# The first stage by quarters of x with column means from TensorE, and the pooled query products behind the first keys and queries

## The diff under test

x is loaded in quarters. TensorE takes each quarter's patch means straight from the images, DVE adds columns by fours for the pooling alone, and centring, squares and division also go by quarters. The second half's patches are normed partly on DVE. Three weights (keys, queries, values of head 0) are loaded ahead of the 16 pooled ones; their places in `ORDER` and so the slots freed keep the old order, with the pooled ones first. TensorE makes the first two products of the first keys and queries, then all pooled ones, then the third products. The x beside the windows is copied from x on ScalarE, not loaded; the taps are loaded by ScalarE's queue.

```diff
-ORDER = [("wqk_w", k) for k in range(QKW)]
+QK_FIRST = 0
+ORDER = [("wqk_w", k) for k in range(QKW)] + [(w, 0) for w in ("w_k", "w_q", "w_v")]
+
+LOADED_FIRST = [ORDER.index((w, 0)) for w in ("w_k", "w_q", "w_v")]
+LOADED_FIRST += [n for n in range(len(ORDER)) if n not in LOADED_FIRST]
 for _h in range(H):
     _wv = [("wv_w", _h * PER_HEAD + k) for k in range(PER_HEAD)]
     _a, _b = (0, 0) if _h in (0, H - 1) else (BEFORE_Q, BEFORE_Q + BEFORE_V)
-    ORDER += [("w_k", _h)] + _wv[:_a] + [("w_q", _h)] + _wv[_a:_b] + [("w_v", _h)] + _wv[_b:]
+    if _h == 0:
+        ORDER += _wv
+    else:
+        ORDER += [("w_k", _h)] + _wv[:_a] + [("w_q", _h)] + _wv[_a:_b] + [("w_v", _h)] + _wv[_b:]
...
-        B_MEAN, B_VAR, B_POOL, B_PL = 7, (6, 0), 5, 4
+        B_MEAN, B_VAR, B_POOL, B_PL = (7, 3, 5, 4), (6, 0), 1, 4
...
-            for v in range(2):
-                sp.dma_start(taps_in[0:C, v, :].rearrange("p (w k) -> p w k", w=3), a["wc"][v]).then_inc(s_taps, 16)
-            for n in range(2):
-                sp.dma_start(x_sb[:, n * WS:(n + 1) * WS, :], a["x"][:, n * WS:(n + 1) * WS, :]).then_inc(s_x[n], 16)
+            for q in range(4):
+                sp.dma_start(x_sb[:, q * 2 * PS:(q + 1) * 2 * PS, :], a["x"][:, q * 2 * PS:(q + 1) * 2 * PS, :]).then_inc(s_x[q], 16)
+            for n in LOADED_FIRST[:3]:
+                ring_load(n)
             sp.dma_start(consts[:, :], a["consts"]).then_inc(s_const, 16)
-            for n in range(PLACE["wv_w", WVW - 1] + 1):
+            for n in LOADED_FIRST[3:]:
                 ring_load(n)
-                if n == 3 * QKW:
-                    sp.dma_start(x_out[0:64, :, :], a["x_out"]).then_inc(s_xout, 16)
+            for n in range(len(LOADED_FIRST), PLACE["wv_w", WVW - 1] + 1):
+                ring_load(n)
             for n in range(WOW):
...
+            def column_means(q):
+
+                pe.wait_ge(s_x[q], 16)
+                o = tokens(banks[B_MEAN[q]][:, 0:2 * XB])
+                for f in range(PS):
+                    ins = mm(o, mean_w[:, :], patch_column(x_sb, f)[:, 2 * q:2 * q + 2, :], start=f == 0, stop=f == PS - 1)
+                ins.then_inc(s_mean, 1)
+
+            pe.wait_ge(s_meanw, 1)
+            column_means(0)
+            column_means(1)
+
             pe.wait_ge(s_spreadw, 1)
             pe.wait_ge(s_taps, 32)
             even, odd = [spread_w[0:C, e, :] for e in range(2)]
@@ -659,27 +680,16 @@
                              start=k == 0, stop=k == len(groups) - 1)
             ins.then_inc(s_tpe, 1)
 
-            pe.wait_ge(s_meanw, 1)
-            pe.wait_ge(s_sum4, 2)
-            for e in range(2):
-                sums = sum4[:, :, :].rearrange("p (j e) r -> p j e r", e=2)[:, :, e, :]
-                ins = mm(tokens(banks[B_MEAN][:, :]), mean_w[:, :], sums, start=e == 0, stop=e == 1)
-            ins.then_inc(s_mean, 1)
-
-            pe.wait_ge(s_poolw, 1)
-            ov = banks[B_POOL][:, 0:8 * WT].rearrange("p (q m b) -> p q m b", m=2, b=BL)
-            for yr in range(4):
-                sums = sum4[:, :, :].rearrange("p q (m y b) -> p q m y b", m=2, b=BL)[:, :, :, yr, :]
-                ins = mm(ov, pool_w[:, (yr + 3) % 4, :], sums, start=yr == 0, stop=yr == 3)
-            ins.then_inc(s_pooled, 1)
-
-            pe.wait_ge(s_plq, 1)
-            mm(banks[B_PL][:, 0:WT], mean_w[:, :], pl_sum[:, :], start=True, stop=True).then_inc(s_plv, 1)
-            def project(o, which, h, tok):
+            column_means(2)
+            column_means(3)
+
+            def project(o, which, h, tok, products=range(3)):
 
                 n, slot, hi = split_slot(which, h)
-                pe.wait_ge(s_hi, n + 1)
-                for k, (w, t) in enumerate(((hi[:, :], fl_hi), (ring_lo[:, slot, :], fl_hi), (hi[:, :], fl_lo))):
+                for k in products:
+                    w, t = ((hi[:, :], fl_hi), (ring_lo[:, slot, :], fl_hi), (hi[:, :], fl_lo))[k]
+                    if k == 0:
...
-                ins.then_inc(s_used, 1)
-
-            def project_k(h):
+                if k == 2:
+                    ins.then_inc(s_used, 1)
+
+            def project_k(h, products=range(3)):
                 if h == 0:
-                    pe.wait_ge(s_fl, 2 * PS)
+                    pe.wait_ge(s_fl, 2 * PS - PS // 2)
+                    pe.wait_ge(s_flv, 1)
                 else:
                     pe.wait_ge(s_kc, h)
-                project(banks[B_K][:, :], "w_k", h, slice(0, GT))
-
-            def project_q(h):
+                project(banks[B_K][:, :], "w_k", h, slice(0, GT), products)
...
-            def window_qk(first):
-
-
-                if first == 0:
+            def window_qk(first, end):
+
+
+                if first == QK_FIRST:
                     pe.wait_ge(s_pln, 1)
-                for k in range(first, first + PS):
+                for k in range(first, end):
...
+            def pooled():
+
+                pe.wait_ge(s_poolw, 1)
+                pe.wait_ge(s_sum, 4)
+                pe.wait_ge(s_tcp, 1)
+                ov = banks[B_POOL][:, 0:8 * WT].rearrange("p (q m b) -> p q m b", m=2, b=BL)
+                for yr in range(4):
+                    sums = sum4[:, :, :].rearrange("p q (m y b) -> p q m y b", m=2, b=BL)[:, :, :, yr, :]
+                    ins = mm(ov, pool_w[:, (yr + 3) % 4, :], sums, start=yr == 0, stop=yr == 3)
+                ins.then_inc(s_pooled, 1)
+
             for n in range(2):
-                pe.wait_ge(s_sqr, n + 1)
+                pe.wait_ge(s_sqr, 2 * (n + 1))
                 for f in range(PS):
                     ins = mm(banks[B_VAR[n]][:, 0:4 * XB].rearrange("p (x r) -> p x r", x=4), mean_w[:, :],
                              patch_column(sq, f)[:, 4 * n:4 * n + 4, :], start=f == 0, stop=f == PS - 1)
                 ins.then_inc(s_var, 1)
-            for qk in range(2):
-                window_qk(qk * QKW // 2)
+                if n == 0:
+                    pooled()
+            pe.wait_ge(s_plq, 1)
+            pe.wait_ge(s_meanc, 4)
+            mm(banks[B_PL][:, 0:WT], mean_w[:, :], pl_sum[:, :], start=True, stop=True).then_inc(s_plv, 1)
...
-                project_k(h)
-                if 0 < h < H - 1:
-                    window_projections(BEFORE_Q)
-                project_q(h)
-                if 0 < h < H - 1:
-                    window_projections(BEFORE_V)
+                if h == 0:
+                    project_k(h, (0, 1))
+                    project_q(h, (0, 1))
+                    window_qk(QK_FIRST, QKW)
+                    project_k(h, (2,))
+                    project_q(h, (2,))
+                else:
+                    project_k(h)
+                    if h < H - 1:
+                        window_projections(BEFORE_Q)
+                    project_q(h)
+                    if h < H - 1:
+                        window_projections(BEFORE_V)
...
+            def squares(q):
+                at = slice(q * 2 * PS, (q + 1) * 2 * PS)
+                act.wait_ge(s_cent, q + 1)
+                af(sq[:, at, :], xc[:, at, :], ACT.Square).then_inc(s_sqr, 1)
+                af(mean_s[:, q * 2 * XB:(q + 1) * 2 * XB], banks[B_MEAN[q]][:, 0:2 * XB], ACT.Copy).then_inc(s_meanc, 1)
+
+            squares(0)
+            squares(1)
...
+            def pair_sum(dst, src, q, n):
+
+                d = dst[:, q * n:(q + 1) * n, :]
+                sv = src[:, 2 * q * n:2 * (q + 1) * n, :].rearrange("p (c e) r -> p c e r", e=2)
+                return v.tensor_tensor(out=d, in0=sv[:, :, 0, :], in1=sv[:, :, 1, :], op=ALU.add)
...
+            for q in range(4):
+                dve.wait_ge(s_x[q], 16)
+                done(pair_sum(sum2, x_sb, q, PS))
+                pair_sum(sum4, sum2, q, PS // 2).then_inc(s_sum, 1)
+                dve.wait_ge(s_mean, q + 1)
+                v.tensor_tensor(out=quarter(xc, q), in0=quarter(x_sb, q), in1=per_patch(banks[B_MEAN[q]], 0),
+                                op=ALU.subtract).then_inc(s_cent, 1)
...
+            def divide(n):
+
+                dve.wait_ge(s_sqr, 2 * (n + 1))
+                for q in range(2 * n, 2 * n + 2):
+                    v.tensor_tensor(out=quarter(xc, q), in0=quarter(xc, q), in1=per_patch(rstd, q * 2 * XB), op=ALU.mult).then_inc(s_div, 1)
+
+            def reciprocals(n):
+                half = slice(n * 4 * XB, (n + 1) * 4 * XB)
+                dve.wait_ge(s_std, n + 1)
+                done(v.reciprocal(rstd[:, half], rstd[:, half]))
+
+            reciprocals(0)
...
+            divide(1)
+            dve.wait_ge(s_div, 4)
+            for f in range(PS // 2, PS):
+                ins = v.tensor_scalar(normed(fl_hi, 1, f), unnormed(1, f).rearrange("p x (k b) -> p x k b", b=BL),
+                                      consts[:, PNG + f:PNG + f + 1], consts[:, PNB + f:PNB + f + 1], ALU.mult, ALU.add)
+            ins.then_inc(s_flv, 1)
+
+            def split_low(which, h):
+
+                n, slot, hi = split_slot(which, h)
+                dve.wait_ge(s_hi, n + 1)
```

(4 more changed lines are left out.)

## The program it belongs to

```python
# x: (32, 16, 64, 64); windows of 32x32, patches of 8x8, 8 heads; fp32
xf = x.reshape(b, C, WN, PPW, PS, WN, PPW, PS).transpose(...).reshape(b, NWIN, NPAT, PD)
fl = _ln(xf, pn_g, pn_b)                    # layer norm over each patch (PD = 1024)
pw = _attn(fl, Wqk_p, PDH)                  # q, k = split(fl @ Wqk_p), softmax of q k
pv = _heads(fl @ Wv_p)
pf = einsum(pw, pv) + _dwconv(pv, conv_p_w, conv_p_b, PPW)
pf = _merge(pf) @ Wout_p
pooled = x.reshape(b, C, 16, 4, 16, 4).mean((3, 5))
pl = pooled in windows, (b, NWIN, PLD)
ww = _attn(_ln(pl, pln_g, pln_b), Wqk_w, WDH)   # window attention from pooled features
wfeat = einsum(diag_scaled, _heads(pf))
wv = _heads(_ln(xw, wn_g, wn_b) @ Wv_w)     # xw: x in windows, WD = 16384
wf = einsum(nds, wv) + _dwconv(wv, conv_w_w, conv_w_b, WN)
out = wfeat + _merge(wf) @ Wout_w + x
out = out + conv2(relu(conv1(out)))         # 3x3, 16 channels
```

## Baseline

| | before |
|---|---|
| time, median of 3 (lowest to highest) | 447.12 us (445.31 to 454.94) |
| span of the profiled execution | 442.8 us, clock 0.882 |
| PE / DVE / ACT busy | 386.9 / 228.1 / 143.9 us |
| DMA moved | 138.32 MB, mean 312 GB/s |
| first keys' matmul starts | 46.48 us |
| first load issued (taps) / first of x | 0.82 / 1.73 us |
| x beside the windows, one load | 256 KB |
| loads that need no slot freed | x 2 x 1024 KB, constants 155 KB, 19 x 512 KB: 12.2 MB |

### One profiled run, no edit

The page is one execution under the profiler, slowest core; times in us unless marked ns, Lnnn a source line. Parts: engine busy times, 40 slices in busy tenths (PEclk is TensorE's granted clock), DMA queues, the critical chain, the costliest instruction groups (busy, mean ns, idle before and its releaser), DMA issues.

```text
span 442.8 us, 7910 instructions; the slowest of 8 cores (440.7 to 442.8 us)
## 1 busy us (share of the span) xinstructions
PE 386.9 (87%) x3222; PEld 272.3 (61%) x3222; DVE 228.1 (52%) x501; ACT 143.9 (33%) x415; POOL 43.5 (10%) x84
## 2 busy tenths in 40 slices
PE   5569599999999999999999989748867959978986
PEld 4256396776785876776867658446843835845552
DVE  1588836915907609339185382975163071352331
ACT  3137806114205113132151323325153242442222
POOL 7700000000000000000000001600320020004000
PEclk9969878888888888889999989959888997998999
DMA  7999999999999999999999999999999999999911
GB/s 186 327 346 335 314 322 309 334 333 329 327 326 340 335 329 305 343 340 340 295 346 343 334 295 346 333 345 332 314 341 337 332 342 314 343 337 329 323 61 33
DMA packets 35428, 138.32 MB, mean 312 GB/s; under 512 B 4016, under 2 KB 4704, under 8 KB 34624
## 3 DMA queue, kind: packets, MB, share of 16 engines
q1 hardware_dynamic: 35120, 137.13, 94.0%
q0 software_dynamic: 272, 0.69, 0.4%
HBM read 136.75 MB, written 1.05 MB: 311 GB/s over the span
## 4 chain that ended last, share of the span: by engine, by line
PE 67%; DVE 19%; DMA 10%; ACT 3%; issue 1%; SPq 0%; DVEq 0%; ACTq 0%
PE pb L688 25%; PE pb L748 11%; PE pb L859 7%; PE pb L901 5%; PE pb L871 4%; DMA ring<-in_w_k 4%; DVE acc L1270 4%; DMA out_ring<-in_wout_w 4%; PE pb L912 2%; DVE y_sb L1367 2%; PE pb L719 2%; DMA x_sb<-in_x 2%; DVE sum L1170 2%; PE pb L739 2%; PE pb L896 1%; PE pb L793 1%
## 5 line engine op out<-in xcount | busy, mean ns | idle before, releaser
L748 PE MATMUL pb<-ring,xs 128*32 128x256 f32 x1024 | 72.3, 420 | 0.0
L1270 DVE SCALAR_TENSOR_TENSOR acc<-vT,consts,acc 128x528 f32<-128x528 f32 (+1 forms) x64 | 56.6, 884 | 1.7
L1258 DVE TENSOR_REDUCE st<-pb 80x4 f32<-80x512 f32 x8 | 5.5, 686 | 86.4 <-PE pb L719 86.4
L688 PE MATMUL pb<-fl_hi,w_hi 128*128 128x512 f32 (+1 forms) x176 | 45.8, 407 | 2.7 <-ACT fl_hi L991 2.4
L748 PEld LDWEIGHTS pb<-ring,xs 128*32 128x32 f32 x1024 | 30.7, 116 | 25.7 <-issue 6.4
L688 PE MATMUL pb<-fl_hi,ring_lo 128*128 128x512 f32 (+1 forms) x192 | 46.2, 387 | 0.0
L688 PE MATMUL pb<-fl_lo,w_hi 128*128 128x512 f32 (+1 forms) x176 | 42.6, 389 | 3.3 <-DVE fl_lo L1242 3.3
L688 PEld LDWEIGHTS pb<-fl_hi,w_hi 128*128 128x128 f32 x176 | 33.0, 210 | 16.7 <-issue 8.4
L871 PE MATMUL pb<-out_ring,wfT 128*32 128x320 f32 x512 | 40.9, 445 | 2.7 <-DMA out_ring<-in_wout_w 2.7
L688 PEld LDWEIGHTS pb<-fl_hi,ring_lo 128*128 128x128 f32 x192 | 37.2, 208 | 5.4
L688 PEld LDWEIGHTS pb<-fl_lo,w_hi 128*128 128x128 f32 x176 | 33.8, 206 | 8.8 <-DVE fl_lo L1242 3.8
(11 more groups left out here) (202 smaller groups left out, 562.1 us busy)
## 6 DMA issues: line engine op xcount, KB each, us to landing
ring<-in_wv_w SPq DMA_DIRECT2D x128, 512.0 KB, 16.2
out_ring<-in_wout_w SPq DMA_DIRECT2D x64, 640.0 KB, 18.4
ring<-in_wqk_w SPq DMA_DIRECT2D x16, 512.0 KB, 18.3
ring<-in_w_k SPq DMA_DIRECT2D x8, 512.0 KB, 14.6
ring<-in_w_q SPq DMA_DIRECT2D x8, 512.0 KB, 13.9
ring<-in_w_v SPq DMA_DIRECT2D x8, 512.0 KB, 12.1
out_p<-in_wout_p SPq DMA_DIRECT2D x4, 1024.0 KB, 16.1
x_sb<-in_x SPq DMA_DIRECT2D x2, 1024.0 KB, 8.7
```

The lines of the kernel that those rows point to most:

```text
L688: ins = mm(o, w[:, f * D:f * D + D], t[:, f, :].rearrange("p (g t) -> p g t", t=GT)[:, :, tok], start=k == 0 and f == 0, stop=k == 2 and f ...
L748: ins = mm(banks[B_WV][WT * j:WT * j + WT, 0:256], xs[:, q % (2 * PER_HEAD), :], w[:, 256 * j:256 * j + 256], start=q == 0, stop=q == WVW - 1)
L1270: done(v.scalar_tensor_tensor(out=fo, in0=fi, scalar=consts[:, DWP + t:DWP + t + 1], in1=fo, op0=ALU.mult, op1=ALU.add))
```

## Timing with the edit

The edit cost 1.6% of the run time.

The changed kernel takes 453.8 us (452.14 to 462.6, 4 runs) against 446.51 us before: a ratio of 1.0161, 95% interval 1.0124 to 1.0197, or 7.2 us more.

A forecast was written before the change was run, and what follows sets the result against it. TensorE and the weight loads were taken to bound the kernel. About 9 us of idle DMA, less 0.9, 0.8 and 1 to 2 us, left 5 to 6 us over 446.51: 452 us, range 445 to 459.

The forecast's parts named there:

- Two things run at their limit, TensorE and the loads: After the first stage: TensorE busy through 80 to 110 us, and the DMA engines at a share of 1.01 there.
- No slack to catch up: Opposing case: the weight stream has slack against TensorE, catches up before the last head, and the kernel takes about 442 us.
- The first keys start at about 41.5: End of the first stage: head 0's key products start at about 41.5 us instead of 46.48.
- TensorE's terms: First stage from about 5.5 us: means 9.75, taps 5, variances 9.75, pooling 3 us, ending near 33 us.
- The chain from there to the keys: After TensorE's first-stage work: deviation, reciprocal, division and patches of the second half need some 8 us more.
- The idle stretch, "about 9 us": Weight loads: issued bytes are moved by 41 us, the first slot frees near 49.5, so DMA stands about 9 us.
- No gain on TensorE: After the first keys: 7.51 us of pooled query products now follow them, so the values' product starts near 61.5, as before.
- The terms set against the idle stretch: Savings taken off about 9 us of idle DMA: 0.9 us, 0.8 us and 1 to 2 us, net 5 to 6 later.
- The earlier start of x: Start of the loads: DMA begins 0.9 us earlier, taken off the idle stretch.
- The fuller queue: At 66 to 77 us, where the rate fell to 309 GB/s, loads are in hand: saves 1 to 2 us.
- The bytes not loaded: Loads of x: 256 KB fewer, saving 0.8 us.

## Afterwards

### Why the forecast of a small loss held, and which of its steps did not

The forecast was 452 us, a loss of 5 to 6 us from a stretch without loads; measured were 453.8 us and a loss of 7.2. The mechanism was right. That the size came out so close is in part luck, as several of its terms missed.

**The main cause, as forecast.** The kernel is bound by its stream of weights, and the change stops that stream. The ring that the weights are loaded into has 19 slots, and it gets its first free slot from the first pooled product. The change put 8.9 us of key and query products ahead of it on the slowest core (37.38 to 46.28 us), and the loads in hand ran out at about 40 us. DMA idled 8.7 us in the mean of the cores between 40 and 60 us. With the pooled products put back ahead of all key and query products, and the new first stage kept, the kernel took 445.62 us and DMA did not idle. With that order and the twentieth load held back, it took 455.58 us. With the kernel before, and nothing but the twentieth load held back, DMA idled 10.2 us and the time rose by 11.3 us; held longer, 16.7 us idle cost 17.1 us. So the stopped loads are enough to make the loss, and neither the new first stage nor TensorE's new order is needed for it.

**"Two things run at their limit, TensorE and the loads": only the loads do in every trace.** The row behind it, TensorE busy for all of 80 to 110 us, came from an execution in which it was granted a clock of 0.81. At 0.97 over 80 to 200 us TensorE had time over: in the kernel with the pooled products put back in front, it was busy for 112.75 of these 120 us and waited for weights, at 445.62 us.

**No slack to catch up: right.** A stream with slack would have shown the earlier first stage, at about 442 us. From 80 to 420 us the DMA share is 1.00 before and after, at 331 and 329 GB/s. The Trainium skill (HBM Reference, Specifications) gives about 358 GB/s per core when both cores of a domain stream; the trace stays some 8% under that, and the measured rate is the one to plan with.

**"The first keys start at about 41.5": missed by 4.1 us.** They start at 37.38 (38.9 in the mean of the cores). TensorE's terms were oversized: the variances took 7.24 us (twice 3.62) and not 9.75, the means 8.98 (5.14 + 3.84) and not 9.75, the taps 3.1 and not 5, the pooling 1.89 and not 3. For the variances the granted clock is the reason that the rows show: their 9.75 us before ran in a stretch whose clock fell to 0.66, and after, TensorE's windows from 10 to 28 us have 1.00. It does not explain the others, as the old taps, means and pooling show 1.00 too (3.4 to 6, 16.4 to 20 and 20 to 22.8 us). What the rows show beside them is that TensorE had stood still shortly before: for 3.49 us ahead of the old taps and 7.45 us ahead of the old means, which the pooling follows. Of the new means, the first half came after 6.28 us without work and took 5.14 us, the second, as large and without a gap ahead of it, 3.84. No run isolates this. From the kernel before, two rows of its timeline and one window:

```profile
16.47 3.75 PE L666 MATMUL pb<-sum,mean_w 128*128 128x512 f32 x4 [7.45 <-DVE sum L1170]
...
20.02 2.82 PE L673 MATMUL pb<-sum,pool_w 128*128 128x256 f32 x8
```

```profile
28.00:34.00 6.00, 6.00 (x20) 4.90 (x19) 3.74 (x11) 2.38 (x2) 0.00 (x0) 0.66 1.01 357
```

The last variance ended at 26.7 us and not 33. The chain from there to the keys (deviation, reciprocal, division, patches) was undersized: 10.7 us, not 8.

**The idle stretch, "about 9 us": right in size, by errors that cancel.** It was set between the loads running out at 41 us and a first free slot at 49.5. The slot came free at 47.7 us in the mean of the cores, as the keys started earlier; the products ahead of it took 8.1 us there (8.9 on the slowest core), 8 in the forecast. The loads ran out earlier as well: on four cores DMA idled for 0.8 to 1.0 us before 40 us already, and the mean idle time is 9.1 us from 34 to 60 us.

**"No gain on TensorE": wrong, and without effect.** The first values' product starts at 56.45 us, 5.3 us before the 61.76 of the old kernel on their slowest cores (57.2 and 60.6, so 3.4 us, in the means of the cores). Part of that may be the clock: the old kernel's profiled execution had 0.73 from 50 to 60 us, the new one's 1.00, both as means of the cores. TensorE then stood with 0.00 us busy from 70 to 75 us, until the second head's keys landed at 78.1 us (issued at 58.78, 19.36 us under way). With the pooled products put back in front they landed at 71.5 us (53.75 + 17.77). What the first stage won was turned into waiting for weights.

**The terms set against the idle stretch: two of three mis-sized, one of them taken off wrongly.** The earlier start of x was put at 0.9 us and taken off an idle stretch whose start, 41 us, came from the old kernel's rates. It should not have been: loads that start earlier also run out earlier, and when the first slot comes free stays the same. Off the measured idle time it has to be taken, with what it measured. By 34 us the cores had moved 10.06 MB in the mean, and 9.91 before (296 and 292 GB/s), which is 0.4 us at 331 GB/s. The fuller queue was put at 1 to 2 us, from 309 GB/s before on the slowest core at 66 to 77 us; the mean of the cores there was 328 GB/s. From 60 to 80 us it was 333 GB/s after and 327 before, which is 0.4 us. The bytes not loaded stay at 0.8 us: 138.07 MB were moved, not 138.32. Idle 9.1, less 0.4, 0.4 and 0.8, gives 7.5 us, against 7.2 measured.

**Left open.** The slowest core's span grew by 10.0 us (442.8 to 452.8), while the mean of the eight spans grew by 7.2 (441.9 to 449.0), and in two further executions of the changed kernel that mean was 446.9 and 447.9. Two of the three slowest cores took 79 us to issue the last 36 output weights, the other six 73.5 to 77.5. No run isolates that.

### What to carry to other kernels

When DMA shows a share of 1.00 from start to end, ask of every reordering which instruction frees the first buffer, and compare its time with the time at which the loads in hand run out; here 8 to 9 us of other work in front of it cost 7 us at the end. Work that frees slots goes first even if its result is needed late. An earlier first stage wins little in such a kernel unless it also starts the loads earlier or spares bytes: with the order put back, the whole new stage was worth 1.3 us (interval 0.2 to 2.4), about what the earlier loads (0.4 us) and the spared bytes (0.8 us) give by themselves.

### What the runs showed of the chip beyond the forecast

A higher granted clock of TensorE bought no time here. The profiled execution of the kernel before ran at 0.81 from 80 to 200 us, with TensorE busy without a gap. Its eight cores had mean clocks of 0.882 to 0.887 over their spans, and the spans were 441.9 us in the mean. In twelve executions of the same kernel beside the experiments, in another session, the mean clock of the cores was 0.911 to 0.939, and the mean span 443.0 us. This is what a kernel bound by its loads would show, and it speaks for that cause from another side. The windows of 80 to 200 us, of the kernel before, of the changed one, and of the changed one with the pooled products put back in front:

```profile
80.00:200.00 120.00, 120.00 (x916) 85.73 (x908) 62.71 (x124) 32.78 (x84) 0.00 (x0) 0.81 1.00 332
```

```profile
80.00:200.00 120.00, 112.44 (x978) 80.14 (x977) 66.86 (x132) 34.12 (x86) 0.00 (x0) 0.97 1.00 330
```

```profile
80.00:200.00 120.00, 112.75 (x950) 81.52 (x943) 66.33 (x132) 36.38 (x88) 0.00 (x0) 0.97 1.00 328
```

The last two have the same clock and busy time, and their kernels took 453.8 and 445.62 us. So neither the higher clock nor TensorE's gaps from 80 to 200 us belong to the loss, and its busy time over the whole span (386.9 us before, 374.2 after) says little of the end. A group of 24 query matmuls took 3.71 us at the higher clock, not 4.16.

The level of 0.81 is neither 1.2 nor 2.4 GHz but lies between. The Trainium skill (TensorE: Matmul & The Clock Gate, Part 1) describes a limit of 13/16 once three cores of a die run dense matmuls; the 0.81 that all eight cores of the kernel before show from 60 to 200 us agrees with that. Why its other executions had a higher mean clock, and whether waiting for weights raises the clock, no run here shows: the only trace of that kernel is the one at 0.81.
